# Gate and down moved into a batch's own scoring turn, combined projection weights, stack constants on GpSimd

## What was changed

Gate, up and down of batch `t` are made in turn `t` instead of turn `t - 1`; their buffers get a region of their own. The weights of the second part are turned and multiplied together once (in turns 1 and 2), and the projections of a batch start from its normalised rows, without the product and copy of `aT`; the two products for the keys become one of 64 output rows. The copies of the small weights are spread over steps of turn 1, the loads of small weights and of later batches are issued later, and the constants of the three stacks are written by GpSimd in turns 7, 8 and 9 instead of VectorE in turns 7 and 9.

```diff
     if batch(t + 1):
...
-        if step in GATE_AT:
-            out.append(("gate", t + 1, GATE_AT.index(step)))
-        if step in UP_AT:
-            out.append(("up", t + 1, UP_AT.index(step)))
-        if step == DOWN_AT:
-            out.append(("f", t + 1, 0))
     if batch(t):
         if step == V1_AT:
             out.append(("v1", t, 0))
-        if t == 0 and step == 6:
+        if step in GATE_AT:
+            out.append(("gate", t, GATE_AT.index(step)))
+        if step in UP_AT:
+            out.append(("up", t, UP_AT.index(step)))
+        if step == DOWN_AT:
+            out.append(("f", t, 0))
+        if t == 1 and step == TURN_SMALL_AT:
             out.append(("wT", 0, 0))
+        if t == 2 and step == COMBINE_AT:
+            out.append(("wc", 0, 0))
...
-A_AT, Q_AT, V_AT = 3, (5, 7, 9, 10), 13
+Q_AT, V_AT = (5, 7, 9), 13
...
                 if t == -1 and step == 9:
-                    load_small()
-                    for b in range(2, B):
-                        load_x(b)
+                    load_x(2)
...
+                if t == 0 and step == 2:
+                    load_small()
+                    for b in range(3, B):
+                        load_x(b)
...
+            def combine_weights():
+                bank = take("wc", 0, 0)
+                wait_for(pe, wT_done, 0, 2)
+                pe.wait_ge(wqb_done, 5)
+                pe.matmul(bank[:, 0:2 * P], wa_T[0:QL], wqb.rearrange("k s c -> k (s c)"), start=True, stop=True,
+                          skip_group_check=True)
+                pe.matmul(bank[:, 2 * P:2 * P + 3 * KH * HD], wa_T[QL:], wkvb[QL:].rearrange("k v c -> k (v c)"),
+                          start=False, stop=True, skip_group_check=True).then_inc(made["wc"].sem, 1)
...
-            def first_projection(b):
-                bank = take("a", b, 0)
-                if b == 0:
-                    pe.wait_ge(wqb_done, 5)
-                pe.matmul(bank[0:QL + KVL], wa[:], xn2T_all[:, b, :], start=True, stop=True).then_inc(made["a"].sem, 1)
...
                 if k < 2:
-                    ins = pe.matmul(bank, wqb[:, k], aT[0:QL], start=True, stop=True)
+                    ins = pe.matmul(bank, w_q[:, k], xn2T_all[:, b, :], start=True, stop=True)
                 else:
-                    ins = pe.matmul(bank[0:KH * HD], wkvb[QL:, k - 2], aT[QL:], start=True, stop=True)
+                    ins = pe.matmul(bank[0:2 * KH * HD], w_kv[:, 0:2 * KH * HD], xn2T_all[:, b, :], start=True, stop=True)
...
-            def copy_a(b):
-                bank = misc_wait(act, "a", b, 0)
...
-                nc.scalar.copy(aT, bank[0:QL + KVL]).then_inc(aT_done.sem, 1)
...
-                if t == 0 and step == 6:
-                    small_weights()
+                if t == 1 and step in SMALL_AT:
+                    small_weights(SMALL_AT.index(step))
+                if t == 1 and step == TURN_SMALL_AT + 1:
                     small_turned()
+                if t == 2 and step == COMBINE_AT + 1:
+                    keep_combined()
...
-            def second_consts(which):
-                for n in which:
-                    nc.vector.memset(k_stack[n][32:64], 1.0).then_inc(stack_consts, 1)
-                    nc.vector.memset(k_stack[n][96:128], 1.0).then_inc(stack_consts, 1)
-                    nc.vector.memset(v_ones[n], 0.0).then_inc(stack_consts, 1)
...
-                if t == -2 and step == 1:
-                    prep_over(dve)
-                    second_consts((0, 1))
...
                     if step == 0:
                         route_choice()
-                        second_consts((2,))
...
+            def second_consts(n):
+                if n == 0:
+                    prep_over(pool)
+                elif n == 1:
+                    ffn_over(pool)
+                else:
+                    wait_for(pool, scores1_done, B - 1, STEPS - 1)
+                    wait_for(pool, av_done, B - 1, QUADS - 1)
+                g.memset(v_ones[n], 0.0).then_inc(stack_consts, 1)
+                pool.wait_ge(stack_consts, 3 * n + 1)
+                g.memset(k_stack[n][32:64], 1.0).then_inc(stack_consts, 1)
+                pool.wait_ge(stack_consts, 3 * n + 2)
+                g.memset(k_stack[n][96:128], 1.0).then_inc(stack_consts, 1)
+                pool.wait_ge(stack_consts, 3 * n + 3)
+                g.memset(v_ones[n][:, :, :, HD:HD + 1], 1.0).then_inc(consts, 1)
...
             def second_step(t, step):
+                if step == 1 and 0 <= t + 2 < SBUFS:
+                    second_consts(t + 2)
```

More of the change, by code:

```diff
@@ L327, in program @@
         rope_q = sb("rope_q_sb", [P, 2, T])
[L328 removed]
+        rope_k = sb("rope_k_sb", [2 * KH * HD, T])
         nobody = sb("nobody", [P, ROW])
@@ L331, in program @@
         wkvb = sb("wkvb", [QL + KVL, 3, KH * HD])
+        wa_T = sb("wa_T", [QL + KVL, D])
+        w_q = sb("w_q", [D, 2, P])
+        w_kv = sb("w_kv", [D, 3 * KH * HD])
         gate_T = sb("gate_T", [D, E])
@@ L349, in program @@
         oT1 = sb("oT1", [P, T])
-        r_prep = region("prep_project", 10816)
+        r_prep = region("prep_project", 6656)
+        r_ffn = region("ffn_stack", 4224)
         r_squares = region("squares_experts", 10240)
@@ L365, in program @@
         w_rows = r_prep.take([P, 2 * NC + NC, P])
-        gate_up_T = r_prep.take([D, 2 * NC, P])
-        down_T = r_prep.take([P, NC, D])
         rest = r_prep.take([P, 2, 2, T])
         xn = r_prep.take([P, NB, D])
[L370 to L373, removed]
+        gate_up_T = r_ffn.take([D, 2 * NC, P])
+        down_T = r_ffn.take([P, NC, D])
+        gate_tanh = r_ffn.take([P, T])
+        gate_silu = r_ffn.take([P, T])
+        hidT = r_ffn.take([P, NC, T])
+        f_tanh = r_ffn.take([P, T])
         squares = r_squares.take([P, 2, SLOTS, T])
@@ L382, in program @@
         xn2 = r_sg.take([P, NB, D])
-        for r in (r_prep, r_squares, r_q, r_k, r_v, r_parts, r_xnT, r_gate, r_sg):
+        for r in (r_prep, r_ffn, r_squares, r_q, r_k, r_v, r_parts, r_xnT, r_gate, r_sg):
             r.restart()
-        aT = r_prep.take([QL + KVL, T])
         roped = r_prep.take([P, 2, T])
@@ L391, in program @@
         k_parts = r_prep.take([KH * HD, 3, T], BF16)
[L392 to L396, removed]
+        q_stack = [r.take([P, GH, T], BF16) for r in (r_prep, r_ffn)]
+        k_stack = [r.take([P, KH // 2, T], BF16) for r in (r_prep, r_ffn)]
+        v_ones = [r.take([P, NB, KH, 32]) for r in (r_prep, r_ffn)]
+        minus_max = r_ffn.take([H, 2, NB, P], BF16)
+        maxima = r_ffn.take([P, NB, H])
         experts = r_squares.take([P, E, W_COLS])
@@ L498, in program @@
         lg_done = count("lg_done", 1)
-        wT_done = count("wT_done", 2)
+        wT_done = count("wT_done", 3)
+        wc_done = count("wc_done", 2)
         consts = sem("consts")
@@ L510, in program @@
         sorted_in = [sem(f"sorted_in{i}") for i in range(SRING)]
-        aT_done = count("aT_done", 1)
-        rope_mult = count("rope_mult", 4)
+        rope_mult = count("rope_mult", 3)
         rope_add = count("rope_add", 2)
@@ L562, in misc_wait, with wait_read, ffn_over @@
             return misc_bank_of(kind, b, k)
+        def wait_read(eng, kind, b, k):
+            wait_for(eng, read_by[kind], b, PER_READ.get(kind, k))
         def prep_over(eng):
+            wait_for(eng, part3_done, B - 1, 3)
+        def ffn_over(eng):
             wait_for(eng, gate_done, B - 1, 0)
-            wait_for(eng, part3_done, B - 1, 3)
         block = ctx.enter_context(nc.Block())
@@ L611, in load_small @@
                 load2(rope_q[:], aps["rope_q"])
-                load2(rope_k[:], aps["rope_k"])
+                for swap in range(2):
+                    load2(rope_k[KH * HD * swap:KH * HD * (swap + 1)], aps["rope_k"][:, swap])
             def fill():
@@ L651, in stack @@
                 k, s, r = n // 12, n % 12 // PARTS, n % PARTS
[L652 to L656, removed]
+                if n == 0 and b < SBUFS:
+                    sp.wait_ge(consts, b + 1)
                 if n % 12 == 0:
@@ L729, in take @@
                 if n >= MISC_BANKS:
[L730 to L734, removed]
+                    wait_read(pe, *MISC_USES[n - MISC_BANKS])
                 return misc_bank_of(kind, b, k)
@@ L848, in route_logits @@
                 wait_for(pe, xn2T_done, b, 0)
-                wait_for(pe, wT_done, 0, 1)
+                wait_for(pe, wT_done, 0, 2)
                 for n in range(NB):
@@ L907, in project_v @@
                 for i in range(NB):
-                    last = pe.matmul(bank[:, 32 * i:32 * i + 32], aT[QL:, P * i:P * i + P], wkvb[QL:, 2],
-                                     start=(i == 0), stop=True, skip_group_check=True)
+                    last = pe.matmul(bank[:, 32 * i:32 * i + 32], xn2T_all[:, b, P * i:P * i + P],
+                                     w_kv[:, 2 * KH * HD:], start=(i == 0), stop=True, skip_group_check=True)
                 last.then_inc(made["v"].sem, 1)
```

(77 more changed lines are left out.)

36 lines of the change are left out of this document (16 added, 20 removed).

## The program it belongs to

```python
xn = layernorm(x)
s = L0_attn(xn, Wq, Wk, Wv, Wo)     # 16 heads: (q k)^2, causal, divided by its sum
g = silu(L0_ffn(xn))                # (silu(xn Wg) * (xn Wu)) Wd, integer weights * 1/127
x = x + s * g
xn = layernorm(x)
q = rope(xn @ Wqa @ Wqb)            # 128 -> 64 -> 16 heads of 8
k, v = split(xn @ Wkva @ Wkvb)      # 128 -> 32 -> 4 key heads of 8, each for k and v
s = softmax(rope(q) rope(k) / sqrt(8), causal) v @ Wout + bout
g = silu(top1_of_8_experts(rmsnorm(xn)))
x = x + s * g
```

## Baseline

| what | value |
|---|---|
| median of 3 runs | 946.1 us (943.26 to 947.19) |
| the profiled execution's own time / span | 941.52 us / 939.8 us |
| mean granted TensorE clock | 0.909 |
| TensorE busy (PE) | 783.8 us, 83% |
| VectorE busy (DVE) | 567.3 us, 60% |
| ScalarE busy (ACT) | 472.1 us, 50% |
| GpSimd busy (POOL) | 416.6 us, 44% |
| TensorE, line L801 (gate and up), 96 instructions | 54.0 us |
| TensorE, 80 to 120 us | 35.95 of 40 us |
| VectorE, 80 to 120 us | 19.81 of 40 us |
| TensorE / VectorE, 640 to 720 us | 74.32 / 62.76 of 80 us |

### Profiler output for the unedited kernel

One profiled execution on the slowest core, in us unless ns is written; L12 is line 12 of the kernel. 1 busy time (PEld: TensorE's weight loads), 2 busy tenths in 40 slices (PEclk: granted clock), 3 DMA queues, 4 the chain that ended last, 5 costly groups with the idle time before them and its releaser, 6 DMA issues.

```text
span 939.8 us, 16050 instructions
## 1 busy us (share of the span) xinstructions
PE 783.8 (83%) x5558; PEld 387.5 (41%) x5558; DVE 567.3 (60%) x1346; ACT 472.1 (50%) x920; POOL 416.6 (44%) x587
## 2 busy tenths in 40 slices
PE   4689999999889998898768979989898988888860
PEld 1334343444434343343333434545555554454430
DVE  4543535354544442369878956777877777775426
ACT  1466666656666652610244434554655545554651
POOL 3444444444453532533266843544537334433325
PEclk8999999999999996885778779999999999999975
DMA  4986955555565753353022152252424414222133
GB/s 88 176 102 83 164 68 68 69 68 69 67 85 68 83 66 38 43 163 88 2 39 51 36 130 92 74 117 77 104 93 97 132 61 107 92 95 92 65 90 90
DMA packets 78209, 79.69 MB, mean 85 GB/s; under 512 B 9496, under 2 KB 70914, under 8 KB 78129
## 3 DMA queue, kind: packets, MB, share of 16 engines
q1 hardware_dynamic: 74992, 73.66, 41.0%
q0 software_dynamic: 2272, 4.22, 1.6%
q10 hardware_dynamic: 864, 0.79, 0.8%
HBM read 13.37 MB, written 9.34 MB: 24 GB/s over the span
## 4 chain that ended last, share of the span: by engine, by line
PE 55%; DVE 18%; issue 9%; ACT 8%; POOL 7%; DMA 1%; ACTq 0%; POOLq 0%; SPq 0%; DVEq 0%
PE av_er L763 7%; PE ring_mr_pv L973 6%; PE ring_mr_pv L747 6%; DVE prep_project L1561 5%; PE misc L1019 4%; PE misc L1027 4%; PE misc L788 3%; PE ring_mr_pv L932 3%; PE av_er L954 3%; PE misc L801 3%; PE misc L809 2%; PE ring_mr_pv L928 2%; ACT squares_experts L1078 2%; DVE parts_rows L1600 2%; DVE prep_project L1292 2%
## 5 line engine op out<-in xcount | busy, mean ns | idle before, releaser
L1078 ACT ACTIVATE squares_experts<-ring_mr_pv 128x512 f32<-128x512 f32 x320 | 185.7, 602 | 134.8 <-PE ring_mr_pv L747 131.6
L1561 DVE TENSOR_REDUCE prep_project<-ring_mr_pv 128x1 f32<-128x512 f32 (+3 forms) x352 | 207.0, 633 | 22.7 <-PE ring_mr_pv L932 18.9
L1189 ACT ACTIVATE q_stack_probs<-av_er 128x512 f32<-128x512 f32 x320 | 175.1, 593 | 83.6 <-PE av_er L954 82.4
L1740 POOL TENSOR_SCALAR_AFFINE_SELECT squares_experts<-squares_experts 128x640 f32<-128x640 f32 (+2 forms) x192 | 86.6, 483 | 188.1 <-ACT squares_experts L1078 188.1
L928 PE MATMUL ring_mr_pv<-mask,ident_b 64*128 64x128 bf16 (+2 forms) x704 | 111.3, 260 | 11.1 <-DVE prep_project L1561 10.4
L747 PE MATMUL ring_mr_pv<-q_stack_probs,k_stack_tiles 96*128 96x512 bf16 (+3 forms) x512 | 118.2, 309 | 0.0
L1815 POOL TENSOR_SCALAR_AFFINE_SELECT q_stack_probs<-q_stack_probs 128x512 f32<-128x512 f32 x128 | 83.1, 677 | 68.5 <-ACT q_stack_probs L1189 67.9
L954 PE MATMUL av_er<-prep_project 50*128 50x512 bf16 x240 | 89.3, 406 | 19.9 <-ACT q_stack_probs L1189 13.2
L763 PE MATMUL av_er<-squares_experts,v_ones_stack 128*32 128x512 f32 (+3 forms) x1024 | 98.5, 457 | 4.9 <-POOL squares_experts L1740 4.9
L1840 POOL DMA_INDIRECT expert_out<-sg_tile_out,squares_experts x39 | 39.5, 1013 | 133.0 <-DVE sg_tile_out L1616 131.7
L932 PE MATMUL ring_mr_pv<-prep_project 48*128 48x256 bf16 (+3 forms) x384 | 90.8, 328 | 0.0
(11 more groups left out here) (190 smaller groups left out, 1293.1 us busy)
## 6 DMA issues: line engine op xcount, KB each, us to landing
k_stack_tiles<-squares_experts SPq DMA_DIRECT2D x39, 578.0 KB, 3.3
q_stack_probs<-parts_rows SPq DMA_DIRECT2D x96, 128.0 KB, 4.6
k_stack_tiles<-parts_rows SPq DMA_DIRECT2D x90, 128.0 KB, 6.8
prep_project<-prep_project SPq DMA_DIRECT2D x72, 64.0 KB
sorted_rows<-nobody SPq DMA_DIRECT2D x1, 2515.5 KB, 21.5
squares_experts<-sorted_rows SPq DMA_DIRECT2D x39, 64.5 KB, 3.2
x_all<-L_attn_hidden_states SPq DMA_DIRECT2D x8, 256.0 KB, 7.6
squares_experts<-L_ffn_W SPq DMA_DIRECT2D x1, 2048.0 KB, 7.9
```

The costliest lines, as they stand in the source:

```text
L1078: nc.scalar.activation(squares[:, c % 2, slot], ring[:, n % RING], ACT.Square)\
L1189: nc.scalar.activation(probs[:, u % 2, group_at(n)].rearrange("p h q -> p (h q)"), er[:, n % ER], ACT.Exp, scale=EXP_SCALE).then_inc(exp_d ...
L1561: nc.vector.tensor_reduce(maxima[:, i, h0:h0 + heads], mr[:, (MB * b + n) % MR, 0:heads * keys].rearrange("p (h k) -> p h k", h=heads), AX ...
L1740: g.affine_select(out=view, in_=view, compare_op=ALU.is_ge, fill=0.0, base=0, pattern=pattern, channel_multiplier=-1).then_inc(masked1.sem, 1)
```

## Expected

The prediction took the first part as TensorE-bound, its start and last turn as bound by chains of waits, and the second as close to TensorE-bound, VectorE near behind. 946 - 7 - 4 - 1 - 2 - 6 = 926 us, range 914 to 938.

## Measured

Run time went down by 1.5%.

The changed kernel takes 931.29 us (median of 4 runs, 928.79 to 933.6) against 946.23 us before (median of 4, 943.26 to 947.19). The ratio is 0.9847, 95% interval 0.9813 to 0.9881: 14.5 us less.

What follows compares the result with a forecast made beforehand.

Steps and rivals of the forecast that it cites:

- Start: Before scoring begins: taking gate, up and down of batch 0 out of that turn leaves scoring waiting for its stack; 7 us off.
- Small weights: Copying on VectorE holds TensorE from 43.46 to 47.96 us; spread over a turn with VectorE half idle, 4 us off.
- Turn 7: Turn 7: 9.7 us of work added, 6 us of wait and about 5 us of slow clock removed; 1 us off.
- The third set of constants: The third set leaves VectorE where routing waits; 2 us off.
- Projections: Six batches in second-part turns: two of six 512-column products go, 12.6 us of TensorE, half counted; 6 us off.
- The strongest way to the other side: Turn 7's clock stays low, added work costs up to 20 us, masks wait, second part gains nothing: about 952 us; slower 0.04.

## Afterwards

### Why the prediction was right, and its sum was not

The forecast of 926 us with a range of 914 to 938 us held the measured 931.29 us. Taken by parts, the combined projections and the constants on GpSimd were booked at 19 us (11 of wait and slow clock in turn 7, 2 in turn 9, 6 in the second part); in the changed kernel without the move they took off 22.7 us by the ratio. The move of gate, up and down, with the small weights, was booked as a gain of 1.3 us (7 and 4 won at the start, 9.7 paid in turn 7); it cost 8 to 9 us. The sum was thus 5 us too good, and that it missed by no more is in part luck: what was missing at the start was partly made up by gains that were booked too small.

The main cause of the gain is that TensorE no longer stops, and no longer runs at half clock, at the hand-over from the first part to the second. In the kernel before, VectorE wrote two sets of constants at the beginning of turn 7, 347.92 to 353.89 us, and the division behind them, whose input was ready at 347.63 us, held a PSUM bank that TensorE needed. TensorE waited 2.70 us, the granted clock fell to 0.50 for some 15 us, and turn 7 took 51.8 us. With the constants alone on GpSimd turn 7 took 41.7 us and the kernel 931.0 us against 942.99; with the combined projections alone it took 41.1 us, the clock staying at 1.00 over these 15 us, and the kernel 927.06 us. With both it took 38.7 us and the kernel 922.26 us against 943.48, so these two overlap there. No execution of these three kernels took more than 937.5 us, and none of the kernel before less than 940.7. That the wait made the clock fall is argued from these profiles and not shown: the two went together. The move of gate, up and down then puts 12.3 us back into turn 7 and costs 8 to 9 us of the total (ratio 0.9847 with it, 0.976 without). That leaves the measured 14.5 us.

The Trainium skill says the same of VectorE's order of work: in "PSUM — Partial Sum Buffer", section "Engine vs sequencer instructions", the queues of ScalarE, VectorE and GpSimd are strict FIFO. The trace agrees: the division waited 6.3 us with its input ready. On the clock, the Trainium skill, in "TensorE: Matmul & The Clock Gate", section "Part 1: The HAM clock gate", has the lower level as the default and activity as what releases it. The trace agrees with the two levels, 0.50 and 1.00; what releases the lower one is not shown here, since it stayed through windows in which TensorE shows as busy for 5.00 of 5.00 us.

In the changed kernel itself GpSimd's constants are not what frees turn 7. With them back on VectorE, one set in each of turns 7, 8 and 9, turn 7 took 49.9 us against 51.0, but turn 8 took 49.2 against 42.1: the move had put the second set there.

Point by point:

- Start, 7 us expected from taking gate and down out of turn -1: this step failed. The prediction said that scoring would then wait for its stack, but did not ask when that stack lands. The work filled the wait for it: in the kernel before the stack had landed at 34.2 us, only 2.2 us ahead of the first score at 36.45 us. In the changed kernel TensorE was idle for 11.56 us and scored at 35.87 us, when the stack had landed. In eight profiles the first square lies between 34.8 and 36.5 us with the work moved and between 36.7 and 37.1 without, 1.3 us apart on average. The prediction took the removal of a link for the removal of its time.
- Small weights, 4 us expected from spreading their copies: this failed too. The copies took VectorE from 43.46 us on, but TensorE, idle from 44.89 to 47.96 us, waited 3.07 us for them, and with the copies spread it waited 1.6 to 2.2 us in turn 0 for GpSimd's masks instead. Turn 0 took 45.0 us in the changed kernel against 42.7 before, and 42.1 in two kernels with the same work in it; the 45.0 have a stretch of some 7 us at half clock that the 42.1 do not have. Turn 1 was 0.7 us longer in all four kernels with the move, and turn 2 1.1 us longer wherever the weights were multiplied in it, which the prediction did not price.
- Turn 7, 1 us expected: the turn ended 0.8 us shorter, near the forecast, and the wait behind VectorE's constants, the slow clock after it and the 10 us of work moved in were all there. The sizes were not right: TensorE's wait was 2.70 us and not 6, and the rest, at half clock, was more than the 5 us booked (with the constants alone off VectorE, 7.5 of the 10.2 us that turn 7 lost). From 51.8 to 38.7 us, 13.1 us were to be had and not 11, and the work moved in took 12.3 us, not 9.7. The gain was booked and spent at once, and the move, which spent it, was thought to pay for itself at the start.
- The third set of constants, 2 us expected in turn 9: about right, but not sharply measured. In four kernels with the constants on GpSimd turn 9 was 1.9 to 4.6 us shorter than before. In turn 8, where VectorE is busy almost as long as TensorE (34.9 and 35.9 of 42.1 us in the changed kernel), a set of constants on VectorE cost 7.1 us, a price the prediction did not have.
- Projections, 6 us expected in the turns of the second part: the stretch from turn 10 to the end was 2.5 to 6.0 us shorter in five kernels that have them, so the term was rather too large. One turn makes most of the spread: turn 14 took 64.0 us at a mean clock of 0.89 in three of them, 58.6 at 1.00 and 60.1 at 0.97 in the other two, and 60.0 before. The projections paid in turn 7 too, where TensorE, with one product fewer ahead of it, waited 1.56 us rather than 2.70 and kept its clock.
- The strongest way to the other side, that added work in turn 7 would cost double at a low clock and take the total to 952 us, did not come in this form. The move alone was slower, 958.61 us against 942.99, but turn 7 was only 3.9 us longer; 8.0 us were in turn 8, to which the move brings a set of constants on VectorE, and in the profiled run 7.5 us in turn 11, at a clock of 0.87. In the changed kernel the combined projections hold turn 7 at a clock of 0.93, or 0.97 with the constants back on VectorE.

What stays open: why the clock falls beside one wait and not beside another like it, and how much of the 13.1 us in turn 7 is the clock, beside the wait and the product that is gone.

### What to carry to other kernels

A link on the chain of waits is worth its time only if nothing else would end the same wait soon after; look at when the other inputs land before counting it, above all at the start, where work on an idle engine is free. Constants in an in-order queue can cost more than their length when a division or a reduction behind them holds a bank that TensorE needs: 6 us of them cost 10 us in turn 7, where a stretch at half clock followed. Two repairs of the same stop do not add, and work moved into a stretch that was just repaired spends what the repair won.

### What the runs showed of the hardware

The granted clock can differ where the work and the waits are the same. In turn 14 TensorE's longest waits are the same to 0.1 us in the changed kernel and in the one with nine unread products added at the start, and the turn takes 64.0 us at a clock of 0.89 in one and 58.6 us at 1.00 in the other:

```profile
734.04:798.00 63.96, 56.52 (x431) 33.15 (x430) 45.19 (x85) 29.68 (x61) 26.70 (x32) 0.89 0.33 94
```

```profile
732.10:790.70 58.60, 50.98 (x431) 29.23 (x430) 45.27 (x85) 29.51 (x61) 26.71 (x32) 1.00 0.33 103
```

Nor does the length of one wait decide it: beside a wait of 2.70 us in turn 7 TensorE ran at 0.50 for some 15 us, also through windows in which it shows as busy for 5.00 of 5.00 us, and beside one of 1.56 us at the same place it stayed at 1.00; but in turn 0 it fell beside a wait of 1.57 us (0.57 from 50 to 55 us) and stayed at 1.00 beside one of 2.16 us. So a difference of 3 to 5 us in one turn of one profile can be the clock alone.

GpSimd's long memsets were as quick as VectorE's to within 8% (524 against 485 ns for 128x512 float32, 946 against 912 ns for 32x1024 bfloat16); the short strided one was not (131 against 72 ns for 128x16 float32).
